# Expert stage: one packed word per tile, gathers nine tiles ahead in a ring of eight, loops of eight tiles

**Profile.** How to read it: one execution, slowest core, us unless ns; L and a number is a source line. 1 busy time by engine, 2 the same in 40 slices (tenths; PEclk the granted TensorE clock), 3 DMA queues, 4 the chain that set the end, 5 groups by cost and what they waited for, 6 DMA issues and landing times.

```text
span 1075.0 us, 27163 instructions
## 1 busy us (share of the span) xinstructions
PE 920.7 (86%) x6016; PEld 770.8 (72%) x6017; DVE 766.5 (71%) x1597; ACT 684.4 (64%) x1196; POOL 629.7 (59%) x660
## 2 busy tenths in 40 slices
PE   4998688847899999973399999999899998899994
PEld 4998687833455555542389989898899987898883
DVE  6999699936999999985463664737467567556761
ACT  3988688976888888861554554736356456455741
POOL 3689799853467787774435545554455444455343
PEclk9999899978999999986699999999999999999998
DMA  6445443113101011111995695767768869878543
GB/s 198 158 162 175 140 138 121 59 47 131 40 30 41 30 41 41 40 40 38 285 285 97 139 246 120 191 146 170 198 136 217 207 147 256 204 159 212 122 80 49
DMA packets 107492, 143.51 MB, mean 133 GB/s; under 512 B 14848, under 2 KB 64896, under 8 KB 107296
## 3 DMA queue, kind: packets, MB, share of 16 engines
q1 hardware_dynamic: 87248, 98.88, 29.4%
q0 software_dynamic: 20176, 43.84, 20.8%
HBM read 112.22 MB, written 30.46 MB: 133 GB/s over the span
## 4 chain that ended last, share of the span: by engine, by line
PE 23%; DMA 12%; issue 6%; POOLq 2%; DVEq 2%; POOL 2%; DVE 1%; SPq 1%; ACTq 1%; ACT 1%
DMA out<-s_x,e_target 7%; DMA s_x<-rows,e_index 3%; PE ps_e_gate L1488 2%; PE ps_e_gate L1489 2%; PE ps_e_gate L1490 2%; PE ps_e_up L1488 2%; PE ps_e_up L1489 2%; PE ps_e_up L1490 2%; PE ps_rows_T L1479 2%; POOLq L1312 2%; DMA e_stage_gate_up<-in_L_ffn_Wu 2%; PE ps_e_out L1490 2%; PE ps_e_out L1489 2%; PE ps_e_out L1488 2%; PE ps_hidden_T L1515 1%
## 5 line engine op out<-in xcount | busy, mean ns | idle before, releaser
L1440 POOL DMA_INDIRECT out<-s_x,e_target x80 | 131.5, 1644 | 178.5 <-issue 113.1
L1424 POOL DMA_INDIRECT s_x<-rows,e_index x81 | 92.6, 1144 | 74.9 <-POOL e_index L1421 70.9
L1488 PE MATMUL ps_e_gate<-e_gate_up_high,e_rows_T_high 128*128 x320 | 115.5, 361 | 0.0
L1587 ACT ACTIVATE s_x<-ps_e_out 128x512 f32<-128x512 f32 (+1 forms) x80 | 47.3, 592 | 95.2 <-PE ps_e_out L1493 91.4
L973 POOL DMA_INDIRECT lists<-token_of,place x64 | 78.2, 1222 | 49.9 <-DVE place L1108 34.3
L960 POOL TENSOR_TENSOR hidden_ln<-hidden,s_ln 128x512 f32<-128x512 f32 x64 | 83.6, 1316 | 39.0 <-DVE hidden L1040 23.2
L1489 PE MATMUL ps_e_gate<-e_gate_up_low,e_rows_T_high 128*128 x320 | 101.3, 317 | 0.0
L1488 PE MATMUL ps_e_up<-e_gate_up_high,e_rows_T_high 128*128 x320 | 99.5, 311 | 1.9 <-DVE e_gate_up_low L1606 1.7
L1490 PE MATMUL ps_e_gate<-e_gate_up_high,e_rows_T_low 128*128 x320 | 101.0, 316 | 0.0
L1490 PE MATMUL ps_e_up<-e_gate_up_high,e_rows_T_low 128*128 x320 | 98.8, 309 | 0.0
L1489 PE MATMUL ps_e_up<-e_gate_up_low,e_rows_T_high 128*128 x320 | 98.8, 309 | 0.0
(11 more groups left out here) (217 smaller groups left out, 3108.7 us busy)
## 6 DMA issues: line engine op xcount, KB each, us to landing
e_stage_gate_up<-in_L_ffn_Wg SPq DMA_DIRECT2D x32, 384.0 KB, 5.8
e_stage_gate_up<-in_L_ffn_Wu SPq DMA_DIRECT2D x32, 384.0 KB, 6.7
s_x<-in_gate_T SPq DMA_DIRECT2D x16, 512.0 KB, 5.2
s_x<-in_up_T SPq DMA_DIRECT2D x16, 512.0 KB, 5.3
s_x<-in_down_T SPq DMA_DIRECT2D x16, 512.0 KB, 4.8
e_stage_down<-in_L_ffn_Wd SPq DMA_DIRECT2D x32, 256.0 KB, 4.0
e_stage_down<-in_L_ffn_Wd SPq DMA_DIRECT2D x64, 128.0 KB, 5.1
key<-in_side_T SPq DMA_DIRECT2D x16, 256.0 KB, 5.5
```

What stands on the lines that cost most here:

```text
L1424: nc.gpsimd.indirect_dma_start(x[:, n, :], None, S["rows"], bass.IndirectOffsetOnAxis(idx[:, n:n + 1], 0), bounds_check=TOKENS + P - 1).th ...
L1440: nc.gpsimd.indirect_dma_start(S["out"], bass.IndirectOffsetOnAxis(to[:, n:n + 1], 0), y[:, n, :], None, bounds_check=TOKENS + P - 1, oob_ ...
L1488: nc.tensor.matmul(out, lhs_hi[:, at], rhs_hi(k), start=(k == 0), stop=False)
```

**Timings so far.**

- median of 3 runs: 1074.8 us (1069.62 to 1075.97)
- profiled execution: 1076.7 us, span 1075.0 us
- expert stage: from about 512 us to the end
- TensorE busy, whole span: 920.7 us (86%)
- TensorE busy, 560 to 600 us: 40.00 of 40.00 us, 257 matmuls, clock 1.00
- gathers, adds: 81 and 80 indirect DMAs, 1144 and 1644 ns each on GpSimd
- an add, from issue to landing: 5.0 us (median)
- instruction DMA, 600 to 1000 us: 9 packets, 0.09 MB

**Task.**

```python
def _moe(x2d, Wg, Wu, Wd, cw):
    g = jnp.einsum('th,ehi->eti', x2d, Wg)
    u = jnp.einsum('th,ehi->eti', x2d, Wu)
    a = jax.nn.silu(g) * u * cw.T[:, :, None]
    return jnp.einsum('eti,eih->th', a, Wd)
w, sel = _routing(x, gate_w)          # x: 2048 x 512, sel: 4 of 32 for each token
cw_large = jnp.zeros((T, 32), x.dtype).at[rows, sel].add(w)
cw_small = jnp.zeros((T, 16), x.dtype).at[rows, sel // 2].add(w)
large = _moe(x, Wg, Wu, Wd, cw_large)     # 192 wide
small = _moe(x, cWg, cWu, cWd, cw_small)  # 128 wide
return large + 0.05 * small
```

**Modification.** The four tables become three and a packed word: its base-32 digits are the expert whose gate, up and down weights are to be prepared at this tile (0 for none) and the expert of the tile after it. TensorE builds the word in the routing stage with four small accumulating matmuls in place of one transpose. ScalarE and VectorE read the word once a tile; before, ScalarE read three entries of the next-expert table, and VectorE those three and one of the expert table. VectorE computes the low half of the rows before it fetches the row weight. The ring of gathered rows and its semaphores go from four to eight, and a gather is issued nine tiles ahead. All loops over tiles take eight tiles a turn, and the branches on the number of tiles begin at tile 64 in place of 32. The ring of results stays at four.

```diff
@@ -48,6 +48,7 @@
 ROW = C + E
 SMALL_SCALE = 0.05
 LISTED = TOKENS * K // P + E
+FULL = TOKENS * K // P
 JT = TOKENS // P
 LEAD = 4
@@ -660,7 +661,7 @@
         tile = sb("tile_number", [P, 1], F32)
         passed = hp[:, 1, 4*E:5*E]
         passed_n = hp[:, 1, 5*E:6*E]
-        tab = sb("tile_table", [P, 4], F32)
+        tab = sb("tile_table", [P, 7], F32)
         start = sb("tile_start", [P, 1], F32)
         within = sb("tile_within", [P, 1], F32)
         first = sb("tile_first", [P, 1], F32)
@@ -839,9 +840,13 @@
             pe.wait_ge(counted, 1)
             nc.tensor.matmul(ps_c, S["ones"][:], before[:, 0, :], start=True, stop=True).then_inc(counted, 1)
             pe.wait_ge(tabled, 1)
-            for k in range(4):
-                last = nc.tensor.transpose(ps_tab[0:1, k * P:(k + 1) * P], tab[:, k:k + 1], S["ident"][:])
-            last.then_inc(tab_turned, 1)
+            for k in (0, 1, 3):
+                nc.tensor.transpose(ps_tab[0:1, k * P:(k + 1) * P], tab[:, k:k + 1], S["ident"][:])
+            word = ps_tab[0:1, 2 * P:3 * P]
+            nc.tensor.matmul(word, tab[:, 2:3], S["ident"][:], start=True, stop=False)
+            nc.tensor.matmul(word[:, 1:P], tab[:, 4:5], S["ident"][:, 0:P - 1], start=False, stop=False)
+            nc.tensor.matmul(word[:, 2:P], tab[:, 5:6], S["ident"][:, 0:P - 2], start=False, stop=False)
+            nc.tensor.matmul(word[:, 0:P - 1], tab[:, 6:7], S["ident"][:, 1:P], start=False, stop=True).then_inc(tab_turned, 1)
         @block.scalar
         def _(act):
@@ -1214,7 +1219,10 @@
             then(v.scalar_tensor_tensor(out=tab[:, 1:2], in0=past[:], scalar=float(JT), in1=within[:], op0=ALU.mult, op1=ALU.add))
             v.tensor_scalar(tab[:, 1:2], tab[:, 1:2], float(E * JT), None, ALU.min)
             then(v.tensor_tensor(valid[:], valid[:], first[:], ALU.mult))
-            v.scalar_tensor_tensor(out=tab[:, 2:3], in0=tab[:, 0:1], scalar=2.0, in1=valid[:], op0=ALU.add, op1=ALU.mult).then_inc(tabled, 1)
+            v.tensor_scalar(tab[:, 6:7], tab[:, 0:1], float(E * E * E), None, ALU.mult)
+            then(v.scalar_tensor_tensor(out=tab[:, 2:3], in0=tab[:, 0:1], scalar=2.0, in1=valid[:], op0=ALU.add, op1=ALU.mult))
+            v.tensor_scalar(tab[:, 4:5], tab[:, 2:3], float(E), None, ALU.mult)
+            v.tensor_scalar(tab[:, 5:6], tab[:, 2:3], float(E * E), None, ALU.mult).then_inc(tabled, 1)
             dve.wait_ge(exp_done, 1)
             then(v.tensor_tensor(weight, exps, chosen[:], ALU.mult))
...
@@ -1252,6 +1260,7 @@
         STAGES = 3
         REST = LARGE - P
         XS = 4
+        XG = 8
         gu_hi = sb("e_gate_up_high", [P, SLOTS, 2, CT, WIDE], F32R)
@@ -1262,10 +1271,10 @@
         st_d = sb("e_stage_down", [P, STAGES, 2, C], F32)
         st_sgu = sb("e_stage_small_gate_up", [P, 2, 2, CT, SMALL], F32)
         st_sd = sb("e_stage_small_down", [P, 2, C], F32)
-        idx = sb("e_index", [P, XS], U32)
+        idx = sb("e_index", [P, XG], U32)
         to = sb("e_target", [P, XS], U32)
         flat = S["x"][:].rearrange("p a c -> p (a c)")
-        x = flat[:, XS * C:XS * (C + ROW)].rearrange("p (a c) -> p a c", a=XS)
+        x = flat[:, XS * C:XS * C + XG * ROW].rearrange("p (a c) -> p a c", a=XG)
         weight = sb("e_row_weight", [P, 2], F32)
         xh = sb("e_rows_T_high", [P, 2, CT * P], F32R)
         xl = sb("e_rows_T_low", [P, 2, CT * P], F32R)
...
@@ -1314,30 +1323,38 @@
         def steps(eng, step):
-            end = look(eng, S["tile_end"], 0, E, LISTED)
+            end = look(eng, S["tile_end"], 0, FULL, LISTED)
             step(0, 0, prev=False, older=False)
             step(0, 1, older=False)
-            for n in range(2, XS):
+            for n in range(2, XG):
                 step(0, n)
-            with eng.Fori(1, E // XS) as four:
-                for n in range(XS):
-                    step(four, n)
-            with eng.Fori(E // XS, LISTED // XS) as four:
-                for n in range(0, XS, 2):
-                    with eng.If(end > four * XS + n):
+            with eng.Fori(1, FULL // XG) as eight:
+                for n in range(XG):
+                    step(eight, n)
+            with eng.Fori(FULL // XG, LISTED // XG) as eight:
+                for n in range(0, XG, 2):
+                    with eng.If(end > eight * XG + n):
                         for par in range(2):
-                            step(four, n + par)
+                            step(eight, n + par)
             step(end // XS, 0, t=end, nxt=False, mid=False)
             step(end // XS, 1, t=end + 1, nxt=False, mid=False, prev=False)
             return end
         GATE, UP, DOWN = range(3)
-        def called_for(eng, t, prepare, part):
-
-            n = look(eng, S["tile_next"], t, 0, E - 1)
+        def word_of(eng, t):
+
+            return look(eng, S["tile_word"], t, 0, E ** 4 - 1)
+
+        def called_for(eng, word, t, prepare, part):
+
+            n = (word // E ** part) % E
             with eng.If(n > 0):
                 prepare(n, part, t)
+
+        def expert_after(word):
+
+            return word // E ** 3
         def scales(part):
@@ -1417,53 +1434,55 @@
             def gather(t, n):
                 c = look(pool, S["tile_col"], t, 0, E * JT)
-                pool.wait_ge(xl_done, done(t - XS + 1))
+                if not isinstance(t, int) or t >= XG:
+                    pool.wait_ge(xl_done, done(t - XG + 1))
                 nc.gpsimd.tensor_copy(idx[:, n:n + 1], S["list"][:, bass.ds(c, 1)]).then_inc(indexed, 1)
                 pool.wait_ge(indexed, done(t + 1))
                 pool.sem_inc(index_ready, 1)
                 nc.gpsimd.indirect_dma_start(x[:, n, :], None, S["rows"], bass.IndirectOffsetOnAxis(idx[:, n:n + 1], 0),
                                              bounds_check=TOKENS + P - 1).then_inc(gathered[n], 16)
-            def add(four, n):
-
-                t = four * XS + n
+            def add(eight, n):
+
+                t, slot, turn = eight * XG + n, n % XS, eight * (XG // XS) + n // XS
                 c = look(pool, S["tile_col"], t, 0, E * JT)
                 new_expert = look(pool, S["tile_first"], t, 0, 16)
-                pool.wait_ge(added[n], four * 16 + 16)
-                nc.gpsimd.tensor_copy(to[:, n:n + 1], S["list"][:, bass.ds(c, 1)]).then_inc(targeted, 1)
+                pool.wait_ge(added[slot], turn * 16 + 16)
+                nc.gpsimd.tensor_copy(to[:, slot:slot + 1], S["list"][:, bass.ds(c, 1)]).then_inc(targeted, 1)
                 pool.wait_ge(targeted, done(t + 1))
                 pool.wait_ge(y_done, done(t + 1))
                 for back in range(1, XS):
-                    if not isinstance(four, int) or four or n >= back:
-                        pool.wait_ge(added[(n - back) % XS], (four + (n - back) // XS) * 16 + 16 + new_expert)
+                    if not isinstance(eight, int) or eight or n >= back:
+                        pool.wait_ge(added[(n - back) % XS],
+                                     (eight * (XG // XS) + (n - back) // XS) * 16 + 16 + new_expert)
                 pool.sem_inc(target_ready, 1)
-                nc.gpsimd.indirect_dma_start(S["out"], bass.IndirectOffsetOnAxis(to[:, n:n + 1], 0), y[:, n, :], None,
+                nc.gpsimd.indirect_dma_start(S["out"], bass.IndirectOffsetOnAxis(to[:, slot:slot + 1], 0), y[:, slot, :], None,
                                              bounds_check=TOKENS + P - 1, oob_is_err=True,
-                                             compute_op=ALU.add).then_inc(added[n], 16)
-
-            end = look(pool, S["tile_end"], 0, E, LISTED)
+                                             compute_op=ALU.add).then_inc(added[slot], 16)
+
+            end = look(pool, S["tile_end"], 0, FULL, LISTED)
             pool.wait_ge(S["x_stored"], 16 * (TILES + 1))
-            for t in range(XS + 1):
-                gather(t, t % XS)
+            for t in range(XG + 1):
+                gather(t, t % XG)
             for n in range(XS):
                 pool.wait_ge(added[n], 16)
-            for n in range(XS):
-                gather(n + XS + 1, (n + 1) % XS)
+            for n in range(XG):
+                gather(n + XG + 1, (n + 1) % XG)
                 add(0, n)
-            with pool.Fori(1, E // XS - 1) as four:
-                for n in range(XS):
-                    gather(four * XS + n + XS + 1, (n + 1) % XS)
-                    add(four, n)
-            with pool.Fori(E // XS - 1, LISTED // XS) as four:
-                for n in range(0, XS, 2):
-                    with pool.If(end > four * XS + n + XS):
+            with pool.Fori(1, FULL // XG - 1) as eight:
+                for n in range(XG):
+                    gather(eight * XG + n + XG + 1, (n + 1) % XG)
+                    add(eight, n)
+            with pool.Fori(FULL // XG - 1, LISTED // XG) as eight:
+                for n in range(0, XG, 2):
+                    with pool.If(end > eight * XG + n + XG):
```

(89 more changed lines are left out.)

**Estimate beforehand.** TensorE's pace was taken to bound the expert stage, with at most 28 us to gain; 13 + 6 + 3 − 2 = 20 us saved gave 1055 us, 8 times in 10 between 1041 and 1074.

**Effect.** Change in run time: +1.1%.

The changed kernel takes 1086.12 us (median of 6 runs, 1082.11 to 1092.19), the kernel before 1074.47 us (6 runs beside it, 1069.62 to 1076.25). The ratio is 1.011 with a 95% interval of 1.0082 to 1.0138. Its profiled execution took 1092.19 us with a span of 1090.1 us, one of the longer ones.

A forecast was written before the change was run, and what follows sets the result against it.

The forecast's parts named there:

- The ceiling of 28 us: Expert stage: the most that could be gained, set below 34 us because some matmul records may be missing from the count.
- the 34 us: Expert stage, TensorE: 0.43 us lost a tile over 80 tiles, 6.6 us a tile against 6.17 us undisturbed.
- 13 us of gather waits: Expert stage: TensorE's waits for late rows, without the first wait, to vanish with gathers nine tiles ahead: 13 us saved.
- A small part of the stall moved to GpSimd: GpSimd: the adds keep their ring of four and their 50.1 us of waits; part of the stall moves there.
- 6 us of slow clock: Expert stage, TensorE: the slow stretch behind a stall shrinks, about half as much as the gather waits: 6 us saved.
- 3 us of waits for VectorE: Expert stage: fewer register loads on ScalarE and VectorE save 3 us of TensorE's 9.1 us wait for the rows' low half.
- the three terms: Expert stage: savings of 13 us from gather waits, 6 us from slow clock and 3 us from waits for VectorE.
- the term for the clock: Expert stage, TensorE: 6 us saved from slow stretches that follow stalls.
- The cost at the start: Start of the expert stage: first gathers bring four more tiles' rows while the first weights load, a loss of 2 us.
- a few us: ScalarE and VectorE: two and three register loads fewer a tile, a few us from the 9.1 us; 3 in the sum.
- the rival: Loop heads: eight-tile bodies don't stay loaded, some 11 returns wait about 4 us each, near 1098 us; slower by over 1%: 0.12.
- the tail stays: End of the kernel, after the last tiles: its time was to remain unchanged.

**Why the prediction was wrong.**

The forecast was 1055 us, 20 us faster, with 12% for slower. The kernel became 12 us slower.

The main cause is the loop body of eight tiles. With the old kernel's loops made eight tiles long and nothing else changed, it took 1110.2 us against 1075.5, and the number of instruction packets rose from 68 to 174. From 600 to 1000 us the kernel with loops of four tiles moves 9 instruction packets, the changed kernel 54: the short body stays with the engines, the long one does not. That costs twice.

The first cost is at the end. The loop runs to tile 96 and the input has 80 tiles, so each engine skips the bodies of eight branches (empty branches). The chain that ended last shows there eight pieces of 2.2 to 4.0 us in which the profile shows nothing that was waited for, with 17 instruction packets in 20 us. With the two turns of the loop that hold no tile left out (the empty turns), the changed kernel took 1069.3 us, 17 us less, while the same eight branches gave the old kernel only 3.5 us (1074.3 against 1077.8).

The second cost is in the plateau. Soon after some of the returns to the loop's head ScalarE stood still for up to 5.4 us and VectorE for up to 6.1, and TensorE waited behind them for up to 3.5 us. With nothing but the old kernel's loops made longer, TensorE's waits for the low half of the rows rose from 4.3 to 22.1 us in the plateau.

The Trainium skill, in Runtime: NRT & Kernel Launch, section Instruction fetch mechanics, says that the instruction memory holds two pages of 16 KiB (512 instructions on most engines, more on TensorE) and that a taken branch to a target outside them waits for a DMA fetch. The traces agree in kind: the stalls stand at branches and returns, and instruction packets come with them (17 in the 20 us at the end, none there with the empty turns left out). In the changed kernel the packets are of about 16 KB on one queue (0.56 MB in 34) and of about 8 KB on the other (0.88 MB in 108), and it is the second that grew. Which instructions they carried no trace shows, so that the stalls are waits for code is inferred.

Point by point:

- That TensorE sets the pace, with 6.17 us for an undisturbed tile, was right: the changed kernel has turns 6.15 to 6.17 us apart for long stretches. The ceiling of 28 us on what could be gained was too low. From the 8th turn of rows to the last the old kernel took 482.8 us for 73 tiles, 32 us over 73 times 6.17, so the 34 us that the forecast had first worked out were nearer.
- That the longer lead removes 13 us of gather waits was right: of 13.2 us between 560 and 1045 us none is left. With loops of eight and without the packed word, the lead shortened the stretch from the 8th turn to the last from 501.7 to 490.7 us in one execution each, but gave no net gain in time: 1110.2 and 1110.8 us. A small part of the stall moved to GpSimd, as forecast: its waits for an add to land went from 50.1 to 55.0 us.
- That 6 us of slow clock and 3 us of waits for VectorE go too did not come out. The changed kernel's plateau gained 12.1 us where the three terms promised 22. The waits for VectorE at the turn of rows did not shrink by 3 us there but grew from 4.3 to 12.1, and these 7.8 us with the 3 not gained make up the missing 10. All of TensorE's waits there fell from 19.8 to 13.3 us. The other 5.6 us of the gain, by difference, have the size of the term for the clock, but its granted mean is 0.99 in both stretches, so that this term is not shown.
- The cost at the start, put at 2 us, was mis-sized. The first eight turns took 49.0 us in place of 41.5. Four more tiles of gathered rows shared the DMA engines with a weight transfer that TensorE's third expert needed, and it took 15.15 us in place of 9.44. With those gathers issued later and the empty turns left out, the first turns took 42.3 us and the transfer 10.38; with the gathers issued later alone, 45.0 and 11.39, and the time of 1084.0 us shows no clear gain.
- The packed word, which was counted as "a few us" off the pacing engine, was worth far more, but only set against the longer loops. Taken back alone, together with VectorE's new order, it made the kernel 1110.8 us in place of 1086.1, and 20 of these 24 us lie between the 8th turn and the last (490.7 against 470.7). In loops of eight, ScalarE and VectorE are what TensorE waits for at a turn's head (23.9 us of such waits without the word, 12.1 us with it, in the plateau). Whether the saving is the loads' own time, the fewer instructions of a body, or the new order in which VectorE splits the rows first, was not separated; nor was the word tried in loops of four.
- The loop bodies stood only as the rival, at 11 returns of 4 us and 1098 us. The mechanism was right and its chance of 0.12 too small; the 4 us had no row behind them. The place was half wrong: with the old kernel's loops made eight tiles long, the stretch from the 8th turn to the last grew by 18.9 us and the end, which the forecast called unchanged, by 18.3. The old kernel's loop bound of 96 tiles and the 80 adds in the page were enough to count the empty branches.

The step that failed most is "the tail stays": it grew by 19.1 us, because the longer body made the empty branches dear. In the profiled executions the change comes to start +7.5 us, middle −12.1, end +19.1 and the stretch to the first turn +0.5, together +15.1 us by the unrounded spans, against a forecast of −20. Of these 35 us, 19 are the end, 10 the middle and 5.5 the start. With the empty turns left out and the first gathers issued later, the same change took 1064.9 us, 1.1% under the kernel before, about half of the gain that was forecast.

**What to carry to other kernels.**

Before a loop body is made longer, look at the instruction queues over the plateau: where they are quiet, as with 9 packets in 400 us here, the present body is held, and a doubled one may not be. Count the branches that the real input leaves empty, above all those after the last piece of work: in the loop of eight tiles each cost about 2 us here, and after the last tile there was no work to hide it. Where the start waits for a transfer, as for the third expert's weights here, issue the extra gathers of a deeper prefetch after it.

**What had not been expected of the hardware.**

- An empty branch cost 0.44 us in the loop of four tiles (3.5 us for eight, 1.0 to 5.5 by the interval) and about 2.1 us in the loop of eight (17 us for eight), by the runs with and without them.
- Doubling the loop body, with the same work and the same number of branches, cost 35 us of 1075 us (3%) and 106 more instruction packets.
- The waits for instructions carry no name in the profile: they stand as "issue" on the engine and, through it, as a wait for VectorE or for a copy on TensorE.
